# Second layer: the product with V moved between the second and third pair of score products of a step

## The chip, the cores and the metric

The kernel runs as one program on one core of a Trainium2 chip. The metric is the time on the device in microseconds (us), the median over several executions. TensorE does all matrix products and all transposes, VectorE (DVE) the maxima and most copies that subtract or multiply, ScalarE (ACT) the exponentials and plain copies, GpSimd (POOL) masks and small stackings; the DMAs that matter here are issued by SyncE (SP).

## The reference, cut to what matters

Two layers run one after the other on an input of 2 x 1024 x 512 (two batches). Each layer is `x = x + attention(norm(x)) * silu(ffn(norm(x)))`. The change touches the attention of the second layer only: 32 query heads and 8 key/value heads of 16 values each, 1024 positions, causal:

```
scores = einsum("bhqd,bhkd->bhqk", q, k_h) / sqrt(16)
scores = where(causal, finfo.min, scores)
attn   = softmax(scores)
ctx    = einsum("bhqk,bhkd->bhqd", attn, v_h)
return ctx @ Wo
```

## The kernel before, in words

Each engine has a program of its own, written out by hand in the order in which it shall run; the engines meet only at semaphores (`wait_ge`, `then_inc`). An engine that waits holds up everything behind it. The whole of both layers is done for batch 0, then for batch 1, so the second layer's attention occurs twice.

The second layer's attention goes over 8 groups `g` (one per key/value head, with its 4 query heads), and each group over 12 steps `c` (`CH = 12`). A step stands for one block of 128 keys against a chunk of up to 512 queries (`k_chunks`, L344); for the causal mask the chunks are 512, 384, 256 and 128 wide in steps 0 to 3 and five times 512, then 384, 256 and 128 in steps 4 to 11. In a step TensorE (L952 to L969) does three kinds of things:

- Four **pairs** of score products, j = 0 to 3. The first of a pair is `k_scores` (L900), keys against queries of the chunk two steps ahead; its result goes into one of three PSUM banks, and ScalarE takes its exponential into `p1` (`exp1`, L1166). It waits until the exponential three products earlier has freed the bank. The second is `q_scores` (L891), queries against keys for a later group; its result goes into one of three other banks, and VectorE takes row maxima from it (`maximum`, L1512). It waits in the same way on the maximum three products earlier. Both use 64 of the 128 rows of the array, and the two of a pair use different halves. In groups 6 (from step 6) and 7 there are no `q_scores` left, and in steps 10 and 11 of group 7 no `k_scores`.
- One **T**: `stack_T` (L873), four transposes into one PSUM bank, from which ScalarE (`stack_evac`, L1158) or, for the kind "T1", VectorE (L1506) copies the stacked operands of later groups. Steps 6 and 11 have none; group 6 has them in steps 0, 1, 7 and 8 only, group 7 has none. A T1 is done in steps 4, 5, 9 and 10, and at the start of step 6 TensorE waits until the T1 of step 5 has been copied (L958).
- One **P**: `pv1` (L909), the exponentials of the step's own chunk times V, four products (eight records in the trace) that fill one PSUM bank over a half (steps 0 to 3, steps 4 to 11). It waits for the exponentials, or for POOL's mask where the block lies on the diagonal. In steps 0 and 4 it also waits until ScalarE has copied the bank of the half before out (`out_evac`, L1173), which ScalarE does behind the exponentials and the copy of T of step 3 or 11.

At the end of an even group VectorE divides by the sums of the two groups finished before: `divide_half` (L1537) stands in its order after the maxima of steps 3 and 4 of groups 2, 4 and 6. The maxima of steps 5 and 11 are followed by `max_rows` (L1525).

The lines that set TensorE's order in a step:

```
for j in range(GQ):
    if nxt[0] < NQ1:
        k_scores(*nxt, j)
    if q:
        q_scores(q[0], q[1], q[2] + j)
if x_turn(g, c):
    stack_T(x_turn(g, c))
pv1(g, c)
```

Of the kernel before, what the change touches and what calls it, by code (L numbers as in the profile page):

```python
# [40 lines left out]
def build(nc, a, out):  # L41

    ctx = ExitStack()
    with ctx:
# [272 lines left out]
        def pv_parts(t):  # L317

            c, part = divmod(t - 5, 2)
            return (c, part) if 0 <= c < NC else (None, None)  # L320
# [23 lines left out]
        def k_chunks():  # L344

            return [(i, max(i * P, 512 * half), 512 * (half + 1) - max(i * P, 512 * half))
                    for half in range(2) for i in range(4 * (half + 1))]

        DIAG = [c for c, (i, q0, _) in enumerate(k_chunks()) if q0 == i * P]

        X_PRE = [("K", 0, 0), ("T1", 0, 0), ("T1", 0, 1), ("K", 1, 0), ("T1", 1, 0), ("T2", 0, 0), ("T2", 0, 1)]
# [11 lines left out]
        def x_turn(g, c):  # L363

            what, dg, p, half = X_STEP.get(c, (None, NQ1, 0, 0))
            return (what, g + dg, p, half) if g + dg < NQ1 else None

        def qm_turn(g, c):

            q, p = (g + 1, 1) if c < CH // 2 else (g + 2, 0)  # L370
            return (q, p, GQ * (c % (CH // 2))) if q < NQ1 else None

        def qm_entry(e):

            return (1 - e % 2,) + q_chunks()[e // 2]
# [5 lines left out]
        def _(sp):  # L381
# [22 lines left out]
            for b in range(B):  # L404
# [8 lines left out]
                def load_item(n):  # L413
                    _, kind, g, j = ITEMS[n]
                    need(sp, "w_ready", I0 + n - 1)
                    sp.dma_start(w_st[:, n % 2, :], w_src[kind][GQ * g + j if kind in "qo" else g + j, :, :])\
                        .then_inc(s[f"w_loaded{n % 2}"], 16)
# [69 lines left out]
        def _(pool):  # L487
# [26 lines left out]
            for b in range(B):  # L514
# [3 lines left out]
                def split_lo(n):  # L518
                    _, kind, _, j = ITEMS[n]
                    hi, lo = w_slot(kind, j)  # L520
                    pool.wait_ge(s["w_hi_done"], I0 + n + 1)
                    pool.tensor_tensor(lo, staged(n, kind), hi.bitcast(F), ALU.subtract).then_inc(s["w_ready"], 1)
# [128 lines left out]
        def _(pe):  # L651
# [27 lines left out]
            for b in range(B):  # L679
# [151 lines left out]
                for t in range(LAST + 1):  # L831
# [3 lines left out]
                    c, part = pv_parts(t)  # L835
# [37 lines left out]
                def stack_T(x):  # L873

                    what, g, p, half = x
                    n = X_ORDER[x]
                    pe.wait_ge(s["x_evac"], ONE + XB * b + n)
                    if what == "K":
                        pe.wait_ge(s["kst_ready"], NQ1 * b + g + 1)
                    elif what == "T1":  # L880
                        pe.wait_ge(s["qst_ready"], NQ1 * b + g + 1)
                    else:
                        pe.wait_ge(s["nm_ready"], P0 + 2 * g + p + 1)
                    for i in range(4):
                        t = 4 * half + i
                        src = k_st[:, g % 2, t, :, :] if what == "K" else q_st[:, g % 2, t, 2 * p:2 * p + 2, :]
                        last = pe.matmul(psum[:, X1, i * P:(i + 1) * P].bitcast(R), src.rearrange("p a n -> p (a n)"),  # L887
                                         ident_r[:], start=True, stop=True, is_transpose=True)
                    last.then_inc(s["x_psum"], 1)

                def q_scores(g, p, e):  # L891

                    n = 2 * CH * (2 * g + p) + e
                    h, i, k0, w = qm_entry(e)
                    pe.wait_ge(s["qm_max"], ONE + E0 + max(n - 2, 0))
                    rows = slice(HS * h, HS * h + HS)
                    pe.matmul(psum[:, QM + n % 3, 0:w], qTa[rows, p, i * P:(i + 1) * P], kT1[rows, g % 3, k0:k0 + w],  # L897
                              start=True, stop=True).then_inc(s["qm_psum"], 1)

                def k_scores(g, c, j):  # L900

                    n = NE * g + GQ * c + j
                    i, q0, w = k_chunks()[c]
                    pe.wait_ge(s["km_exp"], ONE + E0 + max(n - 2, 0))
                    rows = slice(HS * (j % 2), HS * (j % 2) + HS)
                    pe.matmul(psum[:, KM + n % 3, 0:w], kT1[rows, g % 3, i * P:(i + 1) * P],  # L906
                              qTb[rows, 2 * (g % 2) + j // 2, q0:q0 + w], start=True, stop=True).then_inc(s["km_psum"], 1)

                def pv1(g, c):  # L909

                    i, q0, w = k_chunks()[c]
                    half = q0 // 512
                    if c in DIAG:
                        pe.wait_ge(s["p_masked"], len(DIAG) * (NQ1 * b + g) + DIAG.index(c) + 1)
                    else:
                        pe.wait_ge(s["km_exp"], ONE + E0 + NE * g + GQ * (c + 1))
                    if i == 0:
                        pe.wait_ge(s["pv1_evac"], ONE + P0 + 2 * g + half)
                    at = q0 - 512 * half
                    for j in range(GQ):  # L920
                        last = pe.matmul(psum[VS * j:VS * (j + 1), Y1, at:at + w], v_st[:, i, g, :], p1[:, c % 3, j, 0:w],  # L921
                                         start=(i == 0), stop=(i == 4 * half + 3))
                    if i == 4 * half + 3:
                        last.then_inc(s["pv1_psum"], 1)
# [27 lines left out]
                for g in range(NQ1):  # L952
                    for c in range(CH):
                        nxt = (g, c + 2) if c + 2 < CH else (g + 1, c + 2 - CH)
                        if c + 2 == CH and g + 1 < NQ1:
                            pe.wait_ge(s["x_evac"], ONE + XB * b + X_ORDER["T2", g + 1, 1, 1] + 1)
                        if c == CH // 2 and g + 2 < NQ1:
                            pe.wait_ge(s["x_evac"], ONE + XB * b + X_ORDER["T1", g + 2, 0, 1] + 1)  # L958
                        if c == 0 and 0 < g < NQ1 - 1:
                            pe.wait_ge(s["x_evac"], ONE + XB * b + X_ORDER["T1", g + 1, 1, 1] + 1)  # L960
                        q = qm_turn(g, c)
                        for j in range(GQ):
                            if nxt[0] < NQ1:
                                k_scores(*nxt, j)
                            if q:
                                q_scores(q[0], q[1], q[2] + j)
                        if x_turn(g, c):
                            stack_T(x_turn(g, c))
                        pv1(g, c)  # L969


                pe.wait_ge(s["wo1_loaded"], 16 * (b + 1))
# [674 lines left out]
```

## Time and profile before

| | |
|---|---|
| median of 3 runs | 3824.14 us (3821.58 to 3833.95) |
| the profiled execution: time, span | 3818.77 us, 3816.7 us |
| mean granted TensorE clock | 0.932 of full speed |
| TensorE, VectorE, ScalarE, POOL busy | 93%, 69%, 49%, 34% of the span |
| steps of the second layer's attention, batch 0 | from 1586.89 to 1902.18 us |
| the same, batch 1 | from 3477.60 to 3784.04 us |

Times in a trace are in us from the span's start. PE is TensorE; L906 is `k_scores`, L897 `q_scores`, L887 T, L921 P, L1171 the exponential, L1177 the copy of P's result, L1519 and L1522 the maxima. The granted clock 1.0 is 2.4 GHz, 0.5 is 1.2 GHz.

### The profile page before, as it was taken

The page shows a single profiled execution, that of the slowest core. Times are in us where ns is not written, and L with a number is a line of the kernel's source. Part 1 is how long each engine was busy: PE and PEld are TensorE (multiplying, and loading weights), DVE is VectorE, ACT ScalarE, POOL GpSimd, SP SyncE. Part 2 cuts the span into 40 slices and gives each one's busy share as a digit, 9 for nine tenths or more (in the row PEclk, how much of TensorE's full clock was granted, in tenths as well). Part 3 has the DMA queues.
Part 4 walks back from the last instruction along what each step waited for, and adds up shares of the span by engine and source line. Part 5 has one row for each costly group of instructions (what it writes and reads, how often), then busy time and mean ns, then how long its engine had stood idle before and what let it go on. Part 6 is the DMA issues. An engine that isn't in the chain of part 4 may idle for free.

```text
span 3816.7 us, 57957 instructions
## 1 busy us (share of the span) xinstructions
PE 3554.9 (93%) x21648; PEld 2814.3 (74%) x21648; DVE 2638.3 (69%) x4921; ACT 1865.8 (49%) x3820; POOL 1285.6 (34%) x1321
## 2 busy tenths in 40 slices
PE   6899999999999997888889999999999999978889
PEld 5688888888888886444367888888888888864443
DVE  5677767767776776777366776777677677767882
ACT  1455555555555551366414555555455555414663
POOL 2534343433434303222125343444334343041210
PEclk8999999999999998688679999999999999987996
DMA  4211110111111010000022110111101010100000
GB/s 148 69 29 37 29 39 20 40 34 29 39 26 42 23 45 31 15 15 15 14 86 70 26 40 23 44 30 31 37 23 45 23 40 22 49 36 9 13 17 31
DMA packets 75575, 136.59 MB, mean 36 GB/s; under 512 B 12962, under 2 KB 13732, under 8 KB 74788
## 3 DMA queue, kind: packets, MB, share of 16 engines
q1 hardware_dynamic: 72932, 127.65, 11.9%
q10 hardware_dynamic: 2368, 5.24, 0.4%
q8 instruction: 176, 2.88, 0.3%
q14 instruction: 99, 0.81, 0.1%
HBM read 73.08 MB, written 9.44 MB: 22 GB/s over the span
## 4 chain that ended last, share of the span: by engine, by line
PE 84%; DVE 9%; issue 3%; ACT 3%; DMA 1%; POOL 0%; DVEq 0%; SPq 0%; ACTq 0%; POOLq 0%
PE psum L228 20%; PE psum L230 19%; PE psum L229 19%; PE psum L782 10%; PE psum L921 4%; PE psum L906 3%; DVE junk L1519 2%; PE psum L897 2%; PE psum L887 2%; DVE nm L1522 2%; PE psum L979 2%; ACT p L1171 1%; PE psum L771 1%; DVE sumT L1541 1%; DVE probs L1383 1%
## 5 line engine op out<-in xcount | busy, mean ns | idle before, releaser
L1392 DVE TENSOR_TENSOR pT_lo<-psum,pT_hi 128x512 fp32r<-128x512 f32 (+1 forms) x1024 | 590.5, 618 | 475.5 <-ACT pT_hi L1098 475.5
L1089 ACT ACTIVATE probs<-psum,stat 128x896 f32<-128x896 f32 x512 | 518.7, 1013 | 333.4 <-DVE stat L1375 331.5
L1098 ACT ACTIVATE pT_hi<-psum 128x512 fp32r<-128x512 f32 (+1 forms) x1024 | 501.0, 544 | 317.0 <-PE psum L782 307.3
L1375 DVE TENSOR_REDUCE stat<-psum 128x1 f32<-128x896 f32 x512 | 553.2, 1081 | 2.7 <-PE psum L230 2.5
L228 PE MATMUL psum<-pT_hi,v_lo 128*128 128x256 f32 x1792 | 500.7, 279 | 3.9 <-issue 3.7
L1383 DVE TENSOR_SCALAR probs<-probs,stat 128x896 f32<-128x896 f32 x512 | 491.0, 959 | 18.2
L230 PE MATMUL psum<-pT_hi,v_hi 128*128 128x256 f32 x1792 | 501.1, 280 | 0.0
L229 PE MATMUL psum<-pT_lo,v_hi 128*128 128x256 f32 x1792 | 498.8, 278 | 0.0
L782 PE MATMUL psum<-ident,probs 128*128 128x128 f32 x3584 | 475.9, 273 | 0.3
L228 PE MATMUL psum<-kT_hi,qT_lo 128*128 128x512 f32 (+1 forms) x1024 | 459.8, 449 | 6.9 <-ACT probs L1089 6.9
L545 POOL TENSOR_TENSOR qT_lo<-q_f,qT_hi 128x512 fp32r<-128x512 f32 x128 | 172.1, 1345 | 845.9 <-ACT qT_hi L1033 845.9
L1171 ACT ACTIVATE p<-psum 128x512 f32<-128x512 f32 (+3 forms) x768 | 324.4, 500 | 218.0 <-PE psum L906 214.9
L782 PEld LDWEIGHTS psum<-ident,probs 128*128 128x128 f32 x3584 | 408.6, 140 | 19.9 <-issue 0.6
L230 PE MATMUL psum<-kT_hi,qT_hi 128*128 128x512 f32 (+1 forms) x1024 | 376.0, 367 | 0.0
L229 PE MATMUL psum<-kT_lo,qT_hi 128*128 128x512 f32 (+1 forms) x1024 | 371.7, 363 | 0.0
L228 PEld LDWEIGHTS psum<-pT_hi,v_lo 128*128 128x128 f32 x1792 | 337.6, 188 | 13.0 <-issue 8.0
L906 PEld LDWEIGHTS psum<-qTb,kT 64*128 64x128 f32 x768 | 141.8, 222 | 272.5 <-ACT p L1171 135.9
L229 PEld LDWEIGHTS psum<-pT_lo,v_hi 128*128 128x128 f32 x1792 | 336.4, 188 | 5.0
L230 PEld LDWEIGHTS psum<-pT_hi,v_hi 128*128 128x128 f32 x1792 | 338.2, 189 | 0.0
L906 PE MATMUL psum<-qTb,kT 64*128 64x512 f32 (+3 forms) x768 | 278.4, 463 | 41.5 <-ACT p L1171 36.8
L897 PE MATMUL psum<-kT,qTa 64*128 64x512 f32 (+3 forms) x768 | 274.4, 472 | 41.4 <-DVE nm L1519 24.5
L535 POOL TENSOR_TENSOR q_f<-raw,cosT 128x512 f32<-128x512 f32 x128 | 204.5, 1597 | 179.9 <-ACT raw L1027 170.4
(234 smaller groups left out, 7231.1 us busy)
## 6 DMA issues: line engine op xcount, KB each, us to landing
swp<-raw SPq DMA_DIRECT2D x320, 128.0 KB, 2.3
w_st<-in_wq SPq DMA_DIRECT2D x64, 256.0 KB, 2.6
w_st<-in_wo SPq DMA_DIRECT2D x64, 256.0 KB, 2.6
pr_x<-in_x SPq DMA_DIRECT2D x1, 4096.0 KB, 14.0
xn<-in_x ACTq DMA_DIRECT2D x2, 2048.0 KB, 9.5
w_st<-in_wk SPq DMA_DIRECT2D x16, 256.0 KB, 2.6
w_st<-in_wv SPq DMA_DIRECT2D x16, 256.0 KB, 2.6
g_scratch<-xn SPq DMA_DIRECT2D x2, 2048.0 KB, 8.6
```

Of the source, the lines that this page charges most:

```text
L228: pe.matmul(dst, ll, rh, start=start, stop=False)
L229: pe.matmul(dst, lh, rl, start=False, stop=False)
L230: return pe.matmul(dst, lh, rh, start=False, stop=stop)
L782: last = pe.matmul(psum[:, TA + i // 4, (i % 4) * P:(i % 4 + 1) * P], probs[:, t % 3, i * P:(i + 1) * P], ident[:], start=True, stop=True, ...
L897: pe.matmul(psum[:, QM + n % 3, 0:w], qTa[rows, p, i * P:(i + 1) * P], kT1[rows, g % 3, k0:k0 + w], start=True, stop=True).then_inc(s["qm_ ...
L906: pe.matmul(psum[:, KM + n % 3, 0:w], kT1[rows, g % 3, i * P:(i + 1) * P], qTb[rows, 2 * (g % 2) + j // 2, q0:q0 + w], start=True, stop=Tr ...
L1089: act.activation(probs[:, t % 3, :], psum[:, 2 * (t % 2):2 * (t % 2) + 2, :] .rearrange("p a n -> p (a n)")[:, 0:KEYS], ACT.Exp, bias=stat ...
L1098: act.activation(pT_hi[:, (t // 2) % 2, 4 * k:4 * k + n, (t % 2) * P:(t % 2 + 1) * P], psum[:, TA + k, 0:n * P].rearrange("p (k n) -> p k ...
L1171: act.activation(p1[:, c % 3, j, 0:w], psum[:, KM + n % 3, 0:w], ACT.Exp).then_inc(s["km_exp"], 1)
L1375: dve.tensor_reduce(stat[:, 0, t % 4:t % 4 + 1], psum[:, 2 * (t % 2):2 * (t % 2) + 2, :] .rearrange("p a n -> p (a n)")[:, 0:KEYS], AX.X, ...
L1383: dve.tensor_scalar(probs[:, t % 3, :], probs[:, t % 3, :], stat[:, 2, t % 4:t % 4 + 1], None, ALU.mult)\
L1392: dve.tensor_tensor(pT_lo[dst], psum[:, TA + k, 0:n * P].rearrange("p (k n) -> p k n", k=n), pT_hi[dst].bitcast(F), ALU.subtract).then_inc ...
```

## The change

The call of `pv1` moves from the end of the step, behind T, into the loop over the pairs, behind the second pair. TensorE's order in a step was pair, pair, pair, pair, T, P; it is pair, pair, P, pair, pair, T. Nothing else is altered: no instruction is added or taken out, and the other engines' programs stay as they are.

```diff
                                 k_scores(*nxt, j)
                             if q:
                                 q_scores(q[0], q[1], q[2] + j)
+                            if j == 1:
+                                pv1(g, c)
                         if x_turn(g, c):
                             stack_T(x_turn(g, c))
-                        pv1(g, c)
```

## Rows read from the trace of the kernel before

**Rows 1.** Page, the chain that ended last: shares of the span by line.
```profile
PE psum L228 20%; PE psum L230 19%; PE psum L229 19%; PE psum L782 10%; PE psum L921 4%; PE psum L906 3%; DVE junk L1519 2%; PE psum L897 2%; PE psum L887 2%; DVE nm L1522 2%; PE psum L979 2%; ACT p L1171 1%; PE psum L771 1%; DVE sumT L1541 1%; DVE probs L1383 1%
```

**Rows 2.** Windows: stretch, length, engines' busy us (instructions), granted clock, DMA.
```profile
1586.89:1902.18 315.29, 281.92 (x1702) 128.76 (x1701) 202.46 (x593) 186.03 (x427) 61.65 (x106) 0.78 0.06 13
3477.60:3784.04 306.44, 267.74 (x1702) 123.15 (x1701) 202.16 (x593) 184.81 (x427) 61.64 (x106) 0.84 0.06 14
1624.40:1659.34 34.94, 31.00 (x233) 15.67 (x232) 27.47 (x91) 24.21 (x56) 9.67 (x18) 1.00 0.07 16
1659.34:1706.39 47.05, 42.54 (x233) 20.14 (x232) 35.24 (x95) 24.77 (x56) 9.65 (x18) 0.67 0.05 12
1868.23:1902.18 33.95, 31.82 (x134) 9.93 (x133) 4.05 (x2) 16.21 (x38) 3.81 (x6) 0.50 0.07 16
...
3550.14:3592.28 42.14, 34.85 (x234) 17.17 (x233) 35.41 (x97) 24.20 (x56) 9.66 (x18) 0.91 0.06 14
```

**Rows 3.** Timeline of TensorE, step 2 of group 3 at clock 1.0, batch 0.
```profile
1710.29 0.49 PE L906 MATMUL psum<-qTb,kT 64*128 64x512 f32 x1
...
1710.63 0.62 PE L906 MATMUL psum<-qTb,kT 64*128 64x512 f32 x2
...
1711.47 0.50 PE L906 MATMUL psum<-qTb,kT 64*128 64x512 f32 x1 [0.22 <-ACT p L1171]
...
1711.92 0.55 PE L887 MATMUL psum<-ident_r,k_st 128*128 128x128 f32 x4
1712.39 0.64 PE L921 MATMUL psum<-p,v_st 128*32 128x256 f32 x8
1712.96 0.50 PE L906 MATMUL psum<-qTb,kT 64*128 64x512 f32 x1
```

**Rows 4.** Timeline of VectorE in the same step, and the T1 copy of step 5.
```profile
1710.86 1.29 DVE L1522 TENSOR_REDUCE nm<-psum 128x1 f32<-128x512 f32 x2 [0.69 <-PE psum L897]
...
1721.73 0.68 DVE L1510 CAST qTa<-psum 128x512 fp32r<-128x512 f32 x1
```

**Rows 5.** Timeline of TensorE, clock 1.0: steps' first score products (1714.14: fourth of step 3).
```profile
1617.25 0.50 PE L906 MATMUL psum<-qTb,kT 64*128 64x512 f32 x1
...
1625.39 0.33 PE L906 MATMUL psum<-qTb,kT 64*128 64x128 f32 x1
...
1714.14 0.50 PE L906 MATMUL psum<-qTb,kT 64*128 64x512 f32 x1 [0.22 <-ACT p L1171]
...
1715.40 0.50 PE L906 MATMUL psum<-qTb,kT 64*128 64x512 f32 x1
...
1722.47 0.50 PE L906 MATMUL psum<-qTb,kT 64*128 64x512 f32 x1 [0.36 <-DVE qTa L1510]
...
1728.33 0.38 PE L906 MATMUL psum<-qTb,kT 64*128 64x256 f32 x1
...
1734.18 0.50 PE L906 MATMUL psum<-qTb,kT 64*128 64x512 f32 x1
```

**Rows 6.** Timeline of ScalarE: the copy of P's result behind step 3.
```profile
1715.90 0.64 ACT L1177 ACTIVATE o_st<-psum 128x512 f32<-128x512 f32 x1
```

**Rows 7.** Timeline of VectorE, group 2 of batch 1: the first half of the division.
```profile
3558.89 3.35 DVE L1541 RECIPROCAL sumT<-sumT 128x512 f32<-128x512 f32 x1
```

**Rows 8.** Timeline of TensorE, step 2 of group 4 at clock 0.5, batch 0.
```profile
1747.51 0.79 PE L906 MATMUL psum<-qTb,kT 64*128 64x512 f32 x1
...
1748.10 1.05 PE L906 MATMUL psum<-qTb,kT 64*128 64x512 f32 x2
...
1748.98 0.79 PE L906 MATMUL psum<-qTb,kT 64*128 64x512 f32 x1
...
1749.70 0.75 PE L887 MATMUL psum<-ident_r,k_st 128*128 128x128 f32 x4
...
1751.40 0.79 PE L906 MATMUL psum<-qTb,kT 64*128 64x512 f32 x1
```

**Rows 9.** Timeline of POOL, group 3: masks for steps 10 and 11.
```profile
1732.42 1.21 POOL L617 TENSOR_SCALAR_AFFINE_SELECT p<-p 128x512 f32<-128x512 f32 x2
```

## The prediction

> **What bounds the kernel now.** I read the page's chain of waits first, for the share that the change can reach. The reader is to see that the first layer's products (L228 to L230, L782) make up most of the chain, and that P (L921) has 4% of it and the score products some 5% [rows 1]. Then the windows, to cut the second layer's attention out: its steps take 315.29 us in batch 0 and 306.44 in batch 1, together 621.7 of the span's 3816.7 [rows 2]. Only there can time come or go.
>
> Within it the windows by group show two regimes. A group at clock 1.0 takes 34.94 us, with TensorE recorded busy for 31.00 of them and VectorE for 27.47, so no engine is full. Group 2 takes 47.05 us in batch 0 at a mean clock of 0.67 and 42.14 in batch 1 at 0.91, and group 7 runs wholly at 0.5 [rows 2]. So there are two questions: what holds a step at clock 1.0, and what happens to the clock.
>
> For the first I read the timeline of one step. Step 2 of group 3 starts at 1710.29, the next at 1712.96: 2.67 us. The first three pairs go out at once (1710.29, 1710.63, 0.23 later). The fourth stands at 1711.47, held by ScalarE's first exponential and, in its second product, by VectorE's first maximum. T follows at 1711.92, P at 1712.39, the next step at 1712.96 [rows 3]. VectorE has its first maximum from 1710.86 and had been idle for 0.69 [rows 4]. So a step is a round: first pair, first maximum, fourth pair, T, P, next first pair. T and P run one after the other while VectorE and ScalarE empty their banks and then stand still.
>
> **The change part by part.** *At clock 1.0, steps with a T.* The order is a round, and the pairs are alike, so "P behind the second pair" is, for P alone, only a turn of the round: there is still one P in every four pairs. What is new is that T and P no longer touch; two pairs stand between them on either side. The longest stretch without a score product falls from T and P together (1711.92 to 1712.96, 1.04 us) to one of them, and I expect the pairs to find their banks free. Then TensorE's own issue sets the step: first to second pair 0.34, second pair to P 0.32, P 0.57, third to fourth pair 0.34, fourth pair to T 0.32, T 0.47, in sum 2.36. The 0.34, 0.57 and 0.47 are differences of starts in [rows 3]. The 0.32 is not in it directly, because the fourth pair of before starts afresh after a wait: there it is 0.45 to T. A pair behind another one runs 0.11 shorter: the two at 1710.63 take 0.62 together with 0.23 between their starts, so 0.39 each against 0.50 [rows 3]. That gives 0.34; 0.32 and 0.45 are the ends, and I take the lower, since in the new order each pair ahead of a P or T stands behind another pair. The step falls from 2.67 to 2.36: -0.31. With 0.45 twice it is 2.62, and the gain is 0.05. The P's width is in both sums and cancels.
>
> The sum counts this gain in steps 0, 1, 2, 7, 8 and 9: 6 x 0.31 = 1.86 us a group. Step 3 I leave as it is, because ScalarE's K copy and P's result copy stand there. Step 10 I leave too: VectorE has wide masked maxima, a T1 copy and the row maxima in steps 10 and 11, and the stretch from step 10 to step 1 (1617.25 to 1625.39, 8.14 us [rows 5]) follows VectorE; of it I count step 0 alone. Steps 6 and 11 have no T and only turn.
>
> *Two waits that come nearer.* P of step 4 needs the copy of P's result. It ended at 1716.54 [rows 6], 2.40 after the fourth pair of step 3 (1714.14 [rows 5]). In the new order the first pair of step 4 comes 0.85 after that pair (0.34 to 0.45, and T's 0.47), and P 0.66 later, at 1.5. So P waits about 0.9, and the third and fourth pair and T behind it on TensorE wait too; VectorE runs dry meanwhile. Less the 0.31 for its T, step 4 loses 0.6; but before, too, the fourth pair waited on an exponential behind that copy, so I count 0.1. In step 5, P now stands ahead of the third and fourth pair, so the last maxima, the row maxima and the T1 copy (0.68, from 1721.73 [rows 4]) come later by a P of 512 columns, about 1 us, of which VectorE's arrears from step 4 hide half; step 6 waits for that copy (it did for 0.36 [rows 5]). That is +0.5. Steps 4 and 5, now 7.07 us (1715.40 to 1722.47 [rows 5]), get +0.6 in groups 0, 1, 3 and 5. In groups 2 and 4 the divisions (3.35 us for the reciprocal, twice [rows 7]) keep VectorE full through these steps either way, and I count nothing.
>
> POOL's queue: its masks for steps 10 and 11 end at 1733.63 [rows 9], and step 10 begins at 1734.18 [rows 5]. P of step 10 moves to 0.66 after that start, which leaves 1.2 us, and 0.6 when steps 8 and 9 are each 0.31 shorter. No wait; with the cover gone it would cost what POOL is late, once a group. The DMAs behind P's result copy are issued by SP after the same copy and are awaited two groups later; they don't enter.
>
> *At clock 0.5.* Here TensorE is full in such a step: 1747.51 to 1751.40, 3.89 us, with 0.59 to the second pair, two pairs in the next 0.88, and 0.72 from the fourth pair to T [rows 8]. The second changeover between pairs and a full-width product costs (0.59 - 0.44) + (0.72 - 0.44) = 0.43, and there is no stall to win back. So a T step at 0.5 gets slower by up to 0.43. In group 6 this meets steps 7 and 8: +0.86. The rest of group 6 and group 7 have no T, turn the round only, and I leave their 33.95 us [rows 2] alone.
>
> *Sum of one batch.* Groups 1, 3 and 5: 3 x (0.6 - 1.86) = -3.8. Groups 2 and 4: 2 x -1.86 = -3.7. Group 0, where the first steps run at 0.5: 0.6 - 1.55 = -0.9. Group 6: -0.93 in steps 0 to 2, +0.86 later, -0.1. In all -8.5, for two batches -17 us. The profiled execution took 3818.77 us, which is 5.37 below the median of 3824.14; the difference taken from the median gives 3807 us.
>
> **The clock** is the unsure part. The trace's windows show that it stands at 0.5 in whole stretches in which TensorE is recorded busy for 31.82 of 33.95 us [rows 2], so it doesn't follow that busy share. Groups 2 of the two batches have the same work, and 47.05 against 42.14 us is what a longer stay at 0.5 costs: 4.9. The new order has denser steps at 1.0, which speaks for fewer falls; it has new pauses in steps 4 and 5 and sparser T steps at 0.5, which speaks for more falls and longer stays. I set these even.
>
> **The rivals.**
> *A, slower: the clock.* The pause of 0.9 us ahead of P in step 4, and the one at step 6, come when the last P was only 128 wide or no P runs, and the clock falls there in groups 0, 1, 3 and 5 of both batches. Eight groups at 4.9 us more is +39; with the -17 it makes +22, 3846 us. It decides from about four such falls more than now. For it: batch 1's group 2 ran below 1.0 on the mean [rows 2]. Against it: VectorE's divisions make pauses three times as long there, and yet that group lost only little clock. The Trainium skill ("TensorE: Matmul & The Clock Gate", section "A second HAM failure mode: psum-queue depth-cycling") says that frequent short idle times of TensorE between groups of products, as its PSUM banks go round, make its clock swing between the two levels, with a loss in throughput. By that rule the pauses taken away would help and the two added would hurt; the trace agrees as far as the clock does swing here (0.67 in group 2 [rows 2]).
>
> *B, no change.* The change from pairs to P costs 0.45 where I took 0.32. The T steps gain 0.05 each, 0.3 in each of six groups, steps 4 and 5 lose 0.6 in four, and group 6 loses 0.9: 2.4 + 0.9 - 1.8 is +1.5 a batch; 3827 us. For it: both 0.45 and 0.32 can be read from the same rows.
>
> *C, more.* VectorE comes near to being the only bound: its 27.47 us of work in a group of 34.94 leave 7.5 idle [rows 2], and a third of that (2.4, in the stretch around step 0 and in steps 6 to 9 too) is used in six groups, -14 a batch; and batch 0's two long stays at 0.5 become as short as batch 1's, -9.8. That is -38, 3786 us.
>
> **How the numbers follow.** Forecast 0.50, A 0.15, B 0.20, C 0.15. About 0.3% (11.5 us) is what a measurement of this kernel can tell from no change. The forecast's own spread, -8 to -27, is beyond that in 0.85 of it: 0.42; with C and a little of B, faster 0.57. The rest of the forecast and most of B: same 0.25. A and a little of B: slower 0.18. The range goes from 3784, just past C, to 3834, half of the way from B to A.
>
> **What would show it.** Right: a group at clock 1.0 of about 33.5 us; T steps 2.4 to 2.8 us long with a first pair that starts 0.47 after T; almost no wait of the fourth pair on maxima in steps 1, 2, 8; a wait of P in step 4 on the copy L1177, and a longer wait of step 6 on L1510; group 7 as long as now. Wrong: if 0.45 or more stands between the second pair and P; if P waits in steps other than 0 and 4; if the windows show 0.5 in odd groups that now run at 1.0; or if group 7 changes its level.

## The result and the profile after

The changed kernel takes 3775.14 us (median of 4 runs, 3770.39 to 3776.54) against 3823.78 (4 runs of the kernel before): the ratio is 0.9865, with a 95% interval from 0.9846 to 0.9885. That is 48.6 us less where 17 were forecast, and below the range's lower end of 3784. The profiled executions, 3818.77 and 3770.39 us, differ by 48.4.

All of it lies where the change is. The windows of the changed kernel, from the first pair of group 0 to the first pair of step 9 of group 7 in each batch, then group 3, group 2 and group 6 of batch 0, each from first pair to first pair (columns as in [rows 2]):

```profile
1583.09:1868.88 285.79, 256.32 (x1687) 114.36 (x1685) 207.90 (x604) 184.33 (x427) 61.34 (x106) 0.83 0.06 15
3446.72:3730.58 283.86, 252.27 (x1687) 112.78 (x1685) 208.03 (x604) 184.28 (x427) 61.37 (x106) 0.85 0.06 15
1690.50:1722.96 32.46, 29.39 (x233) 14.44 (x234) 27.82 (x91) 24.05 (x58) 9.61 (x18) 1.00 0.07 18
1650.49:1690.50 40.01, 36.02 (x233) 16.74 (x234) 35.55 (x95) 24.09 (x58) 9.60 (x18) 0.79 0.06 14
1796.68:1836.49 39.81, 34.80 (x186) 13.92 (x186) 21.55 (x56) 22.92 (x54) 5.08 (x8) 0.70 0.06 14
```

The same stretches of the kernel before, the group last being group 6 of batch 0:

```profile
1820.60:1866.66 46.06, 38.99 (x188) 15.22 (x185) 21.05 (x52) 23.93 (x55) 5.09 (x8) 0.64 0.05 12
1583.29:1898.15 314.86, 281.31 (x1687) 128.90 (x1686) 205.81 (x604) 187.37 (x429) 62.28 (x107) 0.78 0.06 13
3474.00:3780.00 306.00, 267.11 (x1686) 123.28 (x1684) 205.51 (x604) 186.15 (x429) 62.27 (x107) 0.84 0.06 14
```

The two stretches lose 29.1 and 22.1 us, 51.2 together; some 3 us come back outside them. Two things are to be seen. A group at clock 1.0 falls from 34.94 [rows 2] to 32.46 us. And the mean clock rises: group 2 of batch 0 goes from 0.67 and 47.05 us [rows 2] to 0.79 and 40.01, group 6 from 0.64 and 46.06 to 0.70 and 39.81.

To part these two I took every step's length (first pair to first pair) in both traces and sorted the 186 steps of the two stretches by clock. In 111 of them the clock is 1.0 in both kernels: they lose 24.9 us. In the other 75 it is 0.5 for some of the time in one or both: they lose 26.3, of which group 6 has 12.3, groups 2 and 4 have 8.9, group 0 has 7.4, and the others give 2.3 back. The second part is less sure than the first: each trace is one execution, and in the kernel before the stretches of the two batches, which do the same work, differ by 8.9 us.

TensorE's timeline of the changed kernel in group 3, step 2 (which answers to [rows 3]), then the waits of P in step 4 and of step 6:

```profile
1696.27 0.50 PE L906 MATMUL psum<-qTb,kT 64*128 64x512 f32 x1
...
1696.61 0.39 PE L906 MATMUL psum<-qTb,kT 64*128 64x512 f32 x1
1696.93 0.64 PE L921 MATMUL psum<-p,v_st 128*32 128x256 f32 x8
1697.50 0.50 PE L906 MATMUL psum<-qTb,kT 64*128 64x512 f32 x1
...
1697.73 0.39 PE L906 MATMUL psum<-qTb,kT 64*128 64x512 f32 x1
...
1698.05 0.53 PE L887 MATMUL psum<-ident_r,k_st 128*128 128x128 f32 x4
1698.51 0.49 PE L906 MATMUL psum<-qTb,kT 64*128 64x512 f32 x1
...
1702.69 1.07 PE L921 MATMUL psum<-p,v_st 128*32 128x512 f32 x8 [0.91 <-ACT o_st L1178]
...
1708.82 0.49 PE L906 MATMUL psum<-qTb,kT 64*128 64x512 f32 x1 [1.43 <-DVE qTa L1511]
```

VectorE's timeline there, which answers to [rows 4]:

```profile
1696.84 1.29 DVE L1523 TENSOR_REDUCE nm<-psum 128x1 f32<-128x512 f32 x2
...
1699.08 1.29 DVE L1523 TENSOR_REDUCE nm<-psum 128x1 f32<-128x512 f32 x2 [0.23 <-PE psum L897]
...
1708.08 0.68 DVE L1511 CAST qTa<-psum 128x512 fp32r<-128x512 f32 x1
```

(Lines behind L967 are one higher than before.) In step 2 no pair waits any more, where the fourth one did before. The step takes 2.24 us where it took 2.67. VectorE's first maximum, which came after 0.69 us of idleness, now follows without any, and the next after 0.23.

### The profile page after: what moved, and what is told of

It reads as the page before. It is cut to its first block, busy times and chain, and to the rows that moved or that the text cites. A ratio compares the mean times of both kernels' runs of the same rounds, so it can differ in the third digit from the quotient of the medians.

```text
span 3768.3 us, 57957 instructions
## 1 busy us (share of the span) xinstructions
PE 3518.0 (93%) x21648; PEld 2789.1 (74%) x21648; DVE 2642.5 (70%) x4921; ACT 1861.2 (49%) x3820; POOL 1284.5 (34%) x1321
## 4 chain that ended last, share of the span: by engine, by line
PE 83%; DVE 8%; issue 4%; ACT 3%; POOL 1%; DMA 1%; POOLq 0%; DVEq 0%; SPq 0%; ACTq 0%
PE psum L228 20%; PE psum L230 19%; PE psum L229 19%; PE psum L782 10%; PE psum L921 4%; PE psum L906 4%; PE psum L897 2%; PE psum L980 2%; PE psum L887 2%; ACT p L1172 1%; PE psum L771 1%; DVE junk L1520 1%; DVE sumT L1542 1%; DVE nm L1523 1%; DVE probs L1384 1%
## 5 line engine op out<-in xcount | busy, mean ns | idle before, releaser
L1172 ACT ACTIVATE p<-psum 128x512 f32<-128x512 f32 (+3 forms) x768 | 332.8, 498 | 203.0 <-PE psum L906 198.6
L897 PE MATMUL psum<-kT,qTa 64*128 64x512 f32 (+3 forms) x768 | 286.8, 470 | 29.8 <-DVE nm L1520 22.9
L906 PEld LDWEIGHTS psum<-qTb,kT 64*128 64x128 f32 x768 | 131.6, 213 | 216.3 <-ACT p L1172 128.8
```

Of the source, the lines that this page charges most:

```text
L1172: act.activation(p1[:, c % 3, j, 0:w], psum[:, KM + n % 3, 0:w], ACT.Exp).then_inc(s["km_exp"], 1)
```

## The experiments

All are timed against the kernel before on the same chip. A step is again counted from first pair to first pair, and a group "at 1.0" is one in which the granted clock never fell.

**1. T moved along with P.** Is it the distance of T and P that counts, or the place of P?

```diff
                             if j == 1:
+                                if x_turn(g, c):
+                                    stack_T(x_turn(g, c))
                                 pv1(g, c)
-                        if x_turn(g, c):
-                            stack_T(x_turn(g, c))
```

> T is moved along with P: pair, pair, T, P, pair, pair, so the two stand together as before, only two pairs earlier. Theory 1 (apart): the gain comes from T and P standing apart, and the place of P alone is a turn of the round. It expects steps and groups at clock 1.0 as before (34.9 us a group, odd ones perhaps 0.5 more for the waits of steps 4 and 5) and 3815 to 3840 us. Theory 2 (early P): what counts is that P comes earlier in the step, wherever T is. It expects about 32.5 us for an odd group and 3775 us.

Measured: 3883.36 us, ratio 1.0154 (1.0139 to 1.0169). It is slower even than theory 1 said, and a group at 1.0 takes 38.44 us. TensorE's timeline, T and P of step 2, T of step 4, and the first pair of step 6 in group 1, then the windows of this group and of both stretches:

```profile
1638.22 0.54 PE L887 MATMUL psum<-ident_r,k_st 128*128 128x128 f32 x4
1638.69 0.64 PE L921 MATMUL psum<-p,v_st 128*32 128x256 f32 x8
...
1644.41 0.53 PE L887 MATMUL psum<-ident_r,q_st 128*128 128x128 f32 x4 [0.48 <-ACT kT L1165]
...
1652.25 0.49 PE L906 MATMUL psum<-qTb,kT 64*128 64x512 f32 x1 [1.92 <-DVE qTa L1511]
```

```profile
1630.28:1668.72 38.44, 31.02 (x233) 15.00 (x234) 27.91 (x91) 23.75 (x58) 9.71 (x18) 1.00 0.06 15
1581.48:1920.47 338.99, 285.45 (x1686) 127.60 (x1685) 208.59 (x604) 183.17 (x427) 61.99 (x106) 0.78 0.05 13
3499.90:3842.10 342.20, 289.84 (x1686) 129.20 (x1685) 208.79 (x604) 183.14 (x427) 62.01 (x106) 0.76 0.05 12
```

Where T finds its bank free, the steps are as long as before: 2.90 us in step 1 (before 2.91), 2.63 in step 2 (2.67), 3.11 in step 7 (3.12), 2.80 in step 9 (2.78). So an earlier P alone gives these steps nothing, which theory 2 can't explain. One step does get shorter: step 6, which has no T and starts behind TensorE's wait for the T1 copy, takes 2.23 us (2.74 before), as it does in the changed kernel (2.22). The further loss comes from waits that neither theory had: T two pairs earlier asks for its bank before the T before it has been copied out (0.48 us in the row of step 4), and step 6 waits 1.92 for the T1 copy. The 43 us beyond the expected range are these waits, which make a group at 1.0 longer by 3.5 us, and a clock that falls more often: only group 1 of each batch stays at 1.0. The mean clock is lower in batch 1 alone (0.76, 0.84 before; in batch 0 it is 0.78 as before).

**2. P at the end, T in the middle.**

```diff
-                            if j == 1:
-                                pv1(g, c)
-                        if x_turn(g, c):
-                            stack_T(x_turn(g, c))
+                            if j == 1 and x_turn(g, c):
+                                stack_T(x_turn(g, c))
+                        pv1(g, c)
```

> P stays at the end of the step as before, and T goes behind the second pair: pair, pair, T, pair, pair, P. Theory 1 (apart): T and P are apart just as in the changed kernel, so an odd group at clock 1.0 takes 32.5 us or less (down to 31.8, since P of step 4 no longer meets the copy of P's result early and P of step 5 runs while step 6 waits for the T1 copy), and the time is 3760 to 3780 us. Theory 2 (early P): P is where it was, so 3824 us and 34.9 us a group.

Measured: 3795.23 us, ratio 0.9926 (0.9909 to 0.9943). With P where it was, 29 us are gained: theory 2 has fallen. Step 2 takes 2.24 us just as in the changed kernel, step 9 2.32, step 10 2.31. But the time is above the 3760 to 3780 us of theory 1, because no group stays at 1.0: the clock falls about the start of every group, and the stretches have a mean of 0.81. Against the trace of the changed kernel, the 103 steps at 1.0 in both take 0.7 us more in sum, and the other 83 take 18.8 more. Why the clock falls there with this order stays open. TensorE's timeline of step 2 of group 3, then the window of batch 1's stretch:

```profile
1703.28 0.49 PE L906 MATMUL psum<-qTb,kT 64*128 64x512 f32 x1
...
1703.95 0.54 PE L887 MATMUL psum<-ident_r,k_st 128*128 128x128 f32 x4
...
1704.96 0.64 PE L921 MATMUL psum<-p,v_st 128*32 128x256 f32 x8
1705.53 0.50 PE L906 MATMUL psum<-qTb,kT 64*128 64x512 f32 x1
```

```profile
3457.77:3752.36 294.59, 263.32 (x1687) 115.62 (x1685) 208.58 (x604) 187.64 (x429) 62.41 (x107) 0.81 0.06 14
```

**3. P swapped with T at the end**, so that they touch and T is not early.

```diff
-                        if x_turn(g, c):
-                            stack_T(x_turn(g, c))
-                        pv1(g, c)
+                        pv1(g, c)
+                        if x_turn(g, c):
+                            stack_T(x_turn(g, c))
```

> The kernel before with P and T swapped at the end of the step: pair, pair, pair, pair, P, T. They stand together as before, and T is not earlier. Theory 1 (apart): T steps at clock 1.0 stay as before (2.9 in step 1, 2.7 in step 2, 3.1 in step 7, 2.8 in step 9); T1 of step 5 behind P delays the T1 copy little, since that copy ends last; 34.9 to 35.5 us a group and 3815 to 3835 us. Rival: any order with P ahead of T gains, because T's copy then runs beside the next pairs: 3790 us or less.

Measured: 3851.21 us, ratio 1.0065 (1.0045 to 1.0086). TensorE's timeline of steps 1 and 2 of group 3, then the windows of this group and of both stretches:

```profile
1720.17 0.85 PE L921 MATMUL psum<-p,v_st 128*32 128x384 f32 x8
1720.95 0.53 PE L887 MATMUL psum<-ident_r,q_st 128*128 128x128 f32 x4
1721.42 0.50 PE L906 MATMUL psum<-qTb,kT 64*128 64x512 f32 x1
...
1722.66 0.49 PE L906 MATMUL psum<-qTb,kT 64*128 64x512 f32 x1 [0.28 <-ACT p L1171]
```

```profile
1714.65:1750.49 35.84, 30.99 (x236) 15.64 (x233) 27.81 (x91) 23.68 (x57) 9.68 (x18) 1.00 0.07 16
1583.66:1909.12 325.46, 280.19 (x1686) 128.66 (x1684) 208.09 (x604) 183.46 (x429) 62.38 (x107) 0.79 0.05 13
3484.76:3814.70 329.94, 284.64 (x1686) 130.21 (x1685) 208.12 (x604) 183.65 (x429) 62.39 (x107) 0.77 0.05 13
```

The fourth pair waits again, and the steps have their old lengths: 2.90, 2.69, 3.11 and 2.78 in steps 1, 2, 7 and 9. The rival has fallen. With experiment 1 that shows it from both sides for the steps with a T: next to each other in either order there is no gain at 1.0, apart there is. The group at 1.0 and the time are both above what was expected. The group takes 35.84 us, most of all because step 5 takes 3.92 where it took 3.51: step 6 waits longer for the T1 copy behind it (0.78 us, 0.36 before). In the traces the two stretches lose 34.5 us; the 100 steps at 1.0 in both kernels have 6.7 of it, and the other 86, with a low clock for some of the time, 27.8. The mean clock is lower in batch 1 alone (0.77, 0.84 before).

**4. P back at the end in steps 4 and 5, and 5. in step 5 alone.** The first kernel has `c not in (4, 5)` in the condition in the loop and `if c in (4, 5): pv1(g, c)` behind T; the second has 5 alone:

```diff
-                            if j == 1:
+                            if j == 1 and c != 5:
                                 pv1(g, c)
                         if x_turn(g, c):
                             stack_T(x_turn(g, c))
+                        if c == 5:
+                            pv1(g, c)
```

> As the changed kernel, but in steps 4 and 5 P stands at the end of the step as before. Theory 1 with the two waits: steps 4 and 5 of an odd group at clock 1.0 took 7.77 us in the changed kernel and 7.07 before; they come back to 7.0 to 7.2, an odd group to 31.8, and the short falls of the clock behind steps 4 and 5 of odd groups (four in the changed kernel's trace, 1.4 us each) go: 8 x 0.65 + 4 x 1.4 = -11, about 3764 us. Rival: the wait only moves (step 6 waits for the T1 copy all the same): steps 4 to 6 keep their sum, 3775 us.

> As the changed kernel, but P stands at the end in step 5 alone (the kernel with P at the end in steps 4 and 5 ran at 3752 us, with 3.94 us in step 4 and 3.49 in step 5 at clock 1.0; the changed kernel has 3.72 and 4.06). Theory 1: the loss of steps 4 and 5 is the later T1 copy that step 6 waits for, and P's wait in step 4 costs nothing of its own; so step 4 keeps 3.72, step 5 falls to 3.5, an odd group at 1.0 takes 31.9 us, and the time is 3740 to 3755 us. Rival: P's wait in step 4 is what counts; then step 5 alone gives back at most 0.3 of a group and the falls of the clock behind step 4 stay: 3765 to 3775 us.

Measured: 3752.01 us, ratio 0.981 (0.9794 to 0.9827), and 3755.16, ratio 0.9815 (0.98 to 0.983). Both beat the changed kernel; between them the intervals overlap, and both rivals have fallen. The first is faster even than the 3764 us that was expected. A group at 1.0 takes 32.13 and 32.1 us. In the first, step 4 gets longer (3.94 where the changed kernel has 3.72) and step 5 shorter (3.49 where it has 4.06). In the second, step 4 keeps 3.71 and step 5 takes 3.68: P in step 5 now runs while TensorE waits for the T1 copy anyway. TensorE's timeline of the second, P of step 4 and the first pair of step 6 in group 3 (lines behind L967 are three higher here than in the kernel before):

```profile
1702.31 1.07 PE L921 MATMUL psum<-p,v_st 128*32 128x512 f32 x8 [0.91 <-ACT o_st L1180]
...
1708.07 0.49 PE L906 MATMUL psum<-qTb,kT 64*128 64x512 f32 x1 [0.37 <-DVE qTa L1513]
```

P's wait in step 4 is unchanged at 0.91 and does no harm; the wait of step 6 falls from 1.43 to 0.37. So the loss in step 5 was the T1 copy. It is worth about 0.35 a group at 1.0, some 4 us in all. The rest of the 20 us lies in steps with a low clock: between the traces of the changed kernel and of the second one here, the 133 steps at 1.0 in both lose 2.3 us and the other 53 lose 13.1. A group at 1.0, group 6 and both stretches of the first kernel:

```profile
1690.84:1722.97 32.13, 29.75 (x233) 14.59 (x234) 27.91 (x91) 23.88 (x58) 9.65 (x18) 1.00 0.07 18
1795.52:1832.11 36.59, 30.97 (x186) 12.91 (x186) 21.55 (x56) 22.33 (x54) 5.10 (x8) 0.81 0.06 15
1585.01:1860.94 275.93, 247.63 (x1687) 112.04 (x1685) 208.37 (x604) 182.52 (x427) 61.56 (x106) 0.87 0.06 15
3438.48:3714.39 275.91, 247.60 (x1687) 112.03 (x1685) 208.42 (x604) 182.54 (x427) 61.57 (x106) 0.87 0.06 15
```

**6 and 7. Without the reciprocals inside the groups**, old order and new. Does the clock's share come from the stretches in which VectorE divides?

```diff
-                    dve.reciprocal(sumT[:, n % 2, cols], sumT[:, n % 2, cols])
-                    dve.drain()
-                    dve.tensor_tensor(ctxT[:, n, cols], ctxT[:, n, cols], sumT[:, n % 2, cols], ALU.mult)\
-                        .then_inc(s["ctx_ready"], 1)
+                    if n == NQ1 // 2 - 1:
+                        dve.reciprocal(sumT[:, n % 2, cols], sumT[:, n % 2, cols])
+                        dve.drain()
+                    dve.tensor_tensor(ctxT[:, n, cols], ctxT[:, n, cols], sumT[:, n % 2, cols],
+                                      ALU.mult if n == NQ1 // 2 - 1 else ALU.add).then_inc(s["ctx_ready"], 1)
```

> The kernel before without the reciprocals inside the groups: for the first six groups of each batch the sums are added to the results rather than divided into them; only the last two groups are divided. Twelve reciprocals of 3.35 us leave VectorE. It tells whether the clock's share of the gain comes from the stretches in which VectorE divides and TensorE stands still. Both theories: groups 2 and 4 come near to 35 us, group 6 to 38, so about 3770 us.

> The changed kernel without the reciprocals inside the groups, as in the one before it. Theory 1 with a clock share from the divisions: the difference to the kernel without reciprocals and with the old order shrinks from 48 us to that of the steps at clock 1.0, 12 groups of 2.5 and little in group 6: 30 to 36 us, so about 3737 us. Rival (the clock's share is due to the order itself, in steps 10, 11 and 0): the difference stays at 45 us or more, 3725 us.

Measured: 3763.47 us with the old order and 3726.85 with the new, ratios 0.9842 (0.9821 to 0.9864) and 0.9737 (0.9716 to 0.9757). Without divisions the change is worth 36.6 us, not 48.6: just above the 30 to 36 of theory 1, and below its rival's 45. Their stretches, old order, then new:

```profile
1583.30:1865.99 282.69, 255.19 (x1687) 119.98 (x1686) 186.06 (x598) 186.11 (x429) 62.27 (x107) 0.88 0.06 15
3443.36:3721.01 277.65, 247.92 (x1686) 116.71 (x1684) 186.13 (x598) 185.51 (x429) 62.26 (x107) 0.91 0.06 15
```

```profile
1582.23:1845.94 263.71, 239.99 (x1686) 109.15 (x1685) 188.27 (x598) 183.75 (x427) 61.36 (x106) 0.90 0.07 16
3425.40:3688.47 263.07, 239.35 (x1686) 109.28 (x1685) 188.24 (x598) 183.72 (x427) 61.37 (x106) 0.90 0.07 16
```

Sorted as above, the 139 steps at 1.0 in both lose 30.1 us and the other 47 only 3.4 (26.3 with divisions). The difference sits in the groups in which VectorE divides. With divisions the low-clock steps of groups 2, 4 and 6 lose 21.2 us; without them group 6 runs at 1.0 throughout in both orders (30.18 and 28.24 us), and groups 2 and 4 give 4.0 back. So most of what the clock adds goes with the divisions, where TensorE waits for VectorE (2.85 us in step 4 of group 6 of batch 0, in the kernel before). There the new order has P ahead of the wait: with divisions, step 4 of group 6 falls from 7.49 to 5.37 us. Group 0's gain, 7.3 us, is there without them too. And a long stay at 0.5 needs no division: without the reciprocals, group 5 of batch 0 has one in the old order (42.26 us at a mean of 0.72).

**8 and 9. Halves of the change by step.** In the first, P is in the middle in steps 10, 11 and 0 only, in the second in steps 1 to 9 only:

```diff
-                            if j == 1:
+                            if j == 1 and c in (10, 11, 0):
                                 pv1(g, c)
                         if x_turn(g, c):
                             stack_T(x_turn(g, c))
+                        if not (c in (10, 11, 0)):
+                            pv1(g, c)
```

> P stands behind the second pair in steps 10, 11 and 0 of each group only; in the other nine it stays at the end. The tables by step say that these three steps give 0.72 us of a group's 2.48 at clock 1.0 (8.15 to 7.43), 9 us in both batches. Theory 3 (the clock's share sits here): the falls to 0.5 that the kernel before has at the start of step 0 (five groups) and the long low start of group 0 are what the change removes: 2 x 5 us in batch 0's groups 2 and 4, some 1.4 each in three more, 4 each in the two groups 0, in sum some 20 us on top of the 9: about 3795 us. Rival (the clock follows the denser steps everywhere): only the 9 us, 3815 us.

> The other half: P behind the second pair in steps 1 to 9 only, at the end in steps 10, 11 and 0. The steps give 1.76 us of a group's 2.48 at clock 1.0, 21 us in both batches. Theory 3 (the clock's share sits in steps 10, 11 and 0): the falls at step 0 stay, short ones behind steps 4 and 6 of odd groups come on top (four of 1.4): 3805 to 3812 us. Rival: the clock's share comes with the denser steps 1 to 9: 3790 us or less.

Measured: 3802.37 us, ratio 0.9936 (0.9918 to 0.9954), and 3775.58, ratio 0.9863 (0.9841 to 0.9885). A group at 1.0, of the first and of the second:

```profile
1697.60:1732.02 34.42, 31.28 (x234) 15.86 (x234) 27.64 (x91) 24.22 (x57) 9.61 (x18) 1.00 0.07 17
```

```profile
1700.18:1733.29 33.11, 29.45 (x237) 14.08 (x234) 27.79 (x92) 24.04 (x57) 9.67 (x18) 1.00 0.07 17
1808.27:1844.57 36.30, 31.36 (x188) 13.02 (x184) 21.16 (x52) 23.02 (x55) 5.09 (x8) 0.81 0.06 15
```

At 1.0 the halves gain 0.52 and 1.83 us a group, which makes up 2.35 of the 2.48. Their times don't add up: against the 3829.25 us of the kernel before beside them the halves gain 26.9 and 53.7 us, the whole 48.6. The first half gains three times what its steps at 1.0 were to give (9 us) and comes nearer to theory 3 than to its rival, so steps 10, 11 and 0 do have a share of what the clock adds. But the second half alone gains as much as the whole, where theory 3 had 3805 us or more: that the whole share sits in those three steps has fallen. In the second half's kernel the clock still falls at the start of eight groups, as theory 3 expected, but stays low for long in one of them only, and its group 6 (the row at 1808.27) takes 36.30 us at 0.81, less than the changed kernel's 39.81. So the clock's share has no one place in the step order. What decides how long it stays at 0.5 after a given pause stays open.

## Why the prediction was wrong

**The mechanism was right for the steps with a T.** There P's place alone is a turn of the round, and the gain comes from T and P standing apart (experiments 1 to 3). Most terms of the T step held: 0.34 from the first to the second pair, 0.32 from there to P (the lower of the two ends, on which rival B hung), 0.57 for P, and 0.46 from T to the next step for 0.47. The third to the fourth pair took 0.23 and not 0.34, because the pairs are not alike, as I had them. In the changed kernel's group 3 the second of two pairs behind a T or P follows the first after 0.34 us where `q_scores` is 512 wide, 0.28 at 384, 0.23 at 256 and 0.17 at 128. So step 2 takes 2.24 and not 2.36.

**The two waits were right as well.** P in step 4 waits 0.91 us (about 0.9 forecast). Step 4 loses 0.15 (0.1 forecast) and step 5 0.55 (0.5 forecast), and experiment 5 shows that the T1 copy is the cause in step 5. POOL's masks hold nothing up: P of step 10 starts 0.66 after its step.

**The sum at clock 1.0 was too small.** I counted a gain in six steps and left steps 6 and 10 as they were. At 1.0, steps 0, 1, 2, 8 and 9 gained 0.37, 0.44, 0.43, 0.62 and 0.62 and step 10 gained 0.43; steps 3, 7 and 11 lost 0.1 each. The 0.31 was read from step 2 and carried to steps that differ from it. In the kernel before VectorE had been idle for 0.88 and 1.08 us at its first maximum of steps 8 and 9, and for 0.52 in step 10, so "follows VectorE" was no reason to count nothing there:

```profile
1728.87 1.29 DVE L1522 TENSOR_REDUCE nm<-psum 128x1 f32<-128x512 f32 x2 [0.88 <-PE psum L897]
...
1731.92 1.29 DVE L1522 TENSOR_REDUCE nm<-psum 128x1 f32<-128x512 f32 x2 [1.08 <-PE psum L897]
...
1734.75 0.69 DVE L1519 CUSTOM_DVE_ANT_0 junk<-psum,mask_q 128x512 bf16<-128x512 f32 x1 [0.52 <-PE psum L897]
```

In the changed kernel's group 3 it is idle for 0.20 us at most ahead of a maximum in these steps. Step 6, counted as nothing, gained 0.51, for another reason. It starts behind TensorE's wait for the T1 copy, which breaks the round, so here P's place does count: at 1.0 the step takes 2.22 or 2.23 us in every kernel with P in its middle (experiment 1 too) and 2.73 or 2.74 in every one with P at its end (experiment 2 too), group 6 left out. The wait that it loses turns up in step 7; the two together gain 0.44 where I had 0.31. In all, an odd group gains 2.48 us where I had 1.26, and the 111 steps at 1.0 give 24.9 us where my terms for them make 13.2. (One of my terms was wrong by its own rule: step 2 of group 6 has no T, and I counted 0.31 for it.)

**The step that failed is "I set these even".** Both things that I set against each other came. Short falls in steps 4 and 6 of odd groups appeared, four in the trace of the changed kernel, of 1.4 to 1.5 us each (33.9 to 34.0 us for such a group, 32.46 without); the kernel before has two short falls in odd groups, in step 0. Rival A had priced a fall at 4.9. Against them stood much more: the long stays at 0.5 that batch 0's groups 2 and 4 had from their first step on are gone, group 0 gets to 1.0 within its first step, and group 6 is 6.3 and 7.5 us shorter. The steps with a low clock gave 26.3 us where my terms for them make 3.9, with nothing for the clock. Rival C came nearest, with 2.4 us a group at 1.0 and shorter stays in batch 0, but had neither group 0 nor group 6. What decides when the clock falls and how long it stays low, no run here shows. Nor was the T step at 0.5 slower throughout: steps 7 and 8 of group 6 in batch 0 went from 4.43 to 4.67 and from 4.11 to 3.57, -0.3 in sum where I had +0.86.

The rule of the Trainium skill that I weighed ("TensorE: Matmul & The Clock Gate", section "A second HAM failure mode: psum-queue depth-cycling"), that short idle times of TensorE as its PSUM banks go round make the clock swing, agrees with some of the runs and not with others. For it: the mean clock is 0.76 to 0.78 in experiment 1, which adds waits of TensorE on PSUM banks, 0.83 to 0.85 in the changed kernel and 0.87 in experiment 4. Against it: in experiment 2 the fourth pair of step 2 waits as little as in the changed kernel, and the clock is 0.81 in both batches, where the kernel before has 0.84 in batch 1; and without the reciprocals the old order has 0.88 and 0.91, the new one 0.90 and 0.90.

## What to carry to other kernels

In a loop that is a round, ask which two long blocks of the bound engine touch, not where in the body a block is written: T and P next to each other left VectorE idle for 0.7 to 1.1 us ahead of the first maximum in steps 2, 8 and 9, and apart for 0.2 at most. Where a wait breaks the round, as at step 6, the place does count. Where the clock is seen to swing, a row with a low clock is a term of the sum, not noise to be set even: here half of the gain in the traces came from such steps, though no run shows what sets the size of that half. And look at which block can fill a wait that is there anyway: P of step 5 back at the end gave 20 us more than the change itself.

## What the runs showed of the hardware

TensorE's recorded busy share says little of its clock: in experiment 7 the engine was busy for 240 of 264 us at a mean of 0.90, in the kernel before for 281 of 315 at 0.78. And small changes of order move the total by far more than their steps: experiment 3, 0.9 us a group at 1.0, some 11 in all, cost 27.
